# Two transformer layers on one core: the second layer's weights split inside the feed-forward, its last layernorm moved into the next attention

## The chip, the cores and the metric

The kernel runs on one core of one Trainium2 chip. The metric is device microseconds of one execution, as the median of several runs.

## The reference

Four sub-layers follow one another, each with a residual and a layernorm behind it; x is 4 batches of 512 tokens by 512 channels.

```python
x = layernorm(x + attention0(x, wq, wk, wv, wo))        # 32 heads of 16 channels, causal, rotary
x = layernorm(x + ffn0(x, w1, mean_w1, w2, mean_w2, w3, mean_w3))
x = layernorm(x + attention1(x, wq, wk, wv, wo))        # the same with other weights and rotary order
x = layernorm(x + x_times_dequantised(w_idx, absmax) + bias)
# ffn0: W = base + mean|w - base| * sign(w - base);  (silu(x @ W1.T) * (x @ W3.T)) @ W2.T, 1792 wide
```

## The kernel before

Four phases run one after another: `attention_phase` (layer 0), `gated_ffn_phase`, `attention_phase` (layer 1) and `quantised_ffn_phase`. Each is one block: its five engines meet at a barrier at its end, and the next phase's first instructions come behind it. Every product in f32 is made of three matmuls (`product3`, L113 to L115): an operand is split into a high half (a copy to fp32r on ScalarE) and a low half (raw minus high on VectorE), and high by high, high by low and low by high are summed in a bank.

**The attention phase.** A prologue comes ahead of a loop over 142 hand-numbered slots s. In the prologue SP loads the raw weights q, k, v, o (1 MB each) through two buffers `wraw`; `weights_hi` (ScalarE, L659) and `weights_lo` (VectorE, L798) split each whole, 128x2048 at a time. In layer 0 the raw x of batch 0 is split in the same way (L725, L794); in layer 1 the halves of x lie in HBM, and POOL loads them (`load(0)`, L555) behind its own start work, the memsets of `vaug` and `ks` (L526, L528). TensorE then makes eight groups of queries and keys (`queries_keys`, 12 matmuls a group); for each group VectorE applies the rotation (`rope`, L815 to L817), POOL adds (L595), and ScalarE, POOL and VectorE cut the result into three bf16 planes (L670, L559, L674, L803), which SP stores and reads back as stacks of heads. VectorE's prologue also casts the identity and the masks (L827, L828) and holds `weights_lo(2)` behind group 6 and `weights_lo(3)` at its end.

In slot s TensorE makes the scores of head s (L1078, L1084), the transposed scores and exponents of head s - 7 (L1121), a part of the values (L1149) and whatever the functions `qk_at`, `v_at`, `o_at` and `tr_at` put there. The scores of slot s + 1 wait until VectorE's three maxima of slot s (`row_max`, L839) have read the bank. For batch 0 the value projection (`v_at`) stands in slots 0, 2, 4 and 6, one 128-row tile of 12 matmuls in each. Engines run their own instructions in order; what sets the order is this hand-written list.

**The feed-forward phase.** Per batch, FT = 14 steps f of two up-products (24 matmuls), silu on ScalarE, a product and a split on both (L1460, L1464, L1539, L1543), and the down-product of step f - 2 (12 matmuls). Batch 0 is written out; batches 1 to 3 are a hardware loop (`Fori(1, B)`). At a batch's end VectorE adds the residual (L1556) and does the layernorm (L135 to L160), SP stores the rows (L1329); the transposes (L1623), the split of the tiles (L1448, L1549) and their stores (L1335) come behind the first two up-products of the next batch. Behind batch 3 no batch follows, so all of it stands alone at the phase's end:

```python
            with pe.Fori(1, B) as b:
                ...
            transposes(B - 1)
```

Meanwhile POOL dequantises the last phase's weights in pieces (L1398 to L1412) and loads x for the next batch once all up-products of this one are done (L1369).

## Time and profile before

| | |
|---|---|
| median of 3 runs | 1829.83 us (1826.87 to 1831.99) |
| the profiled execution | 1827.34 us, of which its span is 1825.7 us |
| mean granted TensorE clock | 0.94 |
| busy share of the span | PE 85%, VectorE 53%, POOL 45%, ScalarE 39% |
| first attention, up to the barrier | 0 to 615 us |
| feed-forward | 615 to 1136 us |
| second attention | 1136 to about 1742 us |
| quantised feed-forward | to 1825.7 us |

The phases' borders are read from the first instructions behind each barrier. A busy PE counts pipelined matmuls, so a share near 100% says that TensorE had no gap, not that it ran at its peak. Time of an engine off the critical path costs nothing by itself.

### The profile page before, as it was taken

The page shows a single profiled execution, that of the slowest core. Times are in us where ns is not written, and L with a number is a line of the kernel's source. Part 1 is how long each engine was busy: PE and PEld are TensorE (multiplying, and loading weights), DVE is VectorE, ACT ScalarE, POOL GpSimd, SP SyncE. Part 2 cuts the span into 40 slices and gives each one's busy share as a digit, 9 for nine tenths or more (in the row PEclk, how much of TensorE's full clock was granted, in tenths as well). Part 3 has the DMA queues.
Part 4 walks back from the last instruction along what each step waited for, and adds up shares of the span by engine and source line. Part 5 has one row for each costly group of instructions (what it writes and reads, how often), then busy time and mean ns, then how long its engine had stood idle before and what let it go on. Part 6 is the DMA issues. An engine that isn't in the chain of part 4 may idle for free. (4 is left out here: it accounts for less than half of the span.)

```text
span 1825.7 us, 26452 instructions
## 1 busy us (share of the span) xinstructions
PE 1558.3 (85%) x9634; PEld 1054.8 (58%) x9634; DVE 974.2 (53%) x1759; ACT 709.6 (39%) x1018; POOL 827.5 (45%) x1046
## 2 busy tenths in 40 slices
PE   5779999999886889899999994577999999998654
PEld 4445555565553668788788783443555555564343
DVE  6656667576466567411314113565657757666215
ACT  3356646546445344211212111233654644644200
POOL 5236447447444587780853821411532523612132
PEclk9899999999999999999999997788999999999777
DMA  5455655565776533401302203524342462453175
GB/s 200 111 127 132 160 128 157 161 151 155 211 197 186 186 108 105 150 12 58 104 6 75 81 6 97 195 81 105 88 134 67 126 176 74 123 128 97 51 275 184
DMA packets 165140, 226.62 MB, mean 124 GB/s; under 512 B 16800, under 2 KB 126624, under 8 KB 160544
## 3 DMA queue, kind: packets, MB, share of 16 engines
q1 hardware_dynamic: 154048, 188.66, 36.4%
q0 software_dynamic: 5408, 31.46, 5.0%
q10 hardware_dynamic: 5568, 4.98, 0.8%
q8 instruction: 69, 1.13, 0.3%
q14 instruction: 47, 0.39, 0.1%
HBM read 155.06 MB, written 69.21 MB: 123 GB/s over the span
## 5 line engine op out<-in xcount | busy, mean ns | idle before, releaser
L707 ACT ACTIVATE m_a_pt<-banks 128x1280 f32<-128x1280 f32 x256 | 316.8, 1238 | 232.8 <-PE banks L1127 231.4
L839 DVE TENSOR_REDUCE m_a_fm<-banks 128x1 f32<-128x512 f32 (+1 forms) x512 | 278.3, 550 | 136.5 <-PE banks L1084 136.5
L1078 PE MATMUL banks<-m_a_ks,m_a_qs 96*128 96x512 bf16 (+3 forms) x1024 | 255.7, 308 | 33.0 <-DVE m_a_fm L839 22.3
L1121 PE MATMUL banks<-m_a_qs,m_a_ks 99*128 99x512 bf16 (+3 forms) x1024 | 233.1, 306 | 30.3 <-ACT m_a_pt L707 16.4
L839 DVE TENSOR_REDUCE m_a_bm<-banks 128x4 f32<-128x512 f32 x256 | 175.8, 687 | 113.4 <-PE banks L1084 111.8
L1121 PEld LDWEIGHTS banks<-m_a_qs,m_a_ks 99*128 99x128 bf16 x1024 | 91.3, 99 | 204.5 <-issue 86.9
L1149 PE MATMUL banks<-m_a_pt,m_a_vaug 128*17 128x512 f32 (+3 forms) x2048 | 180.8, 449 | 10.4 <-ACT m_a_pt L707 9.0
L113 PE MATMUL banks<-m_x_hi,m_part 128*128 128x512 f32 x448 | 177.1, 395 | 7.9 <-DVE m_pl L1532 6.7
L115 PE MATMUL banks<-m_x_hi,m_part 128*128 128x512 f32 x448 | 175.8, 392 | 0.0
L114 PE MATMUL banks<-m_x_lo,m_part 128*128 128x512 f32 x448 | 175.7, 392 | 0.0
L1084 PE MATMUL banks<-m_a_masks,m_a_identb 128*128 128x128 bf16 (+1 forms) x768 | 173.7, 242 | 0.0
L1127 PE MATMUL banks<-m_a_masks,m_a_identb 128*128 128x128 bf16 (+1 forms) x768 | 173.0, 241 | 0.0
L1539 DVE TENSOR_TENSOR m_f_gate<-banks,m_f_gate 128x512 f32<-128x512 f32 x56 | 38.6, 689 | 245.6 <-ACT m_f_gate L1460 245.5
L1401 POOL TENSOR_SCALAR m_f_code<-m_f_idx 128x256 f32<-128x256 int32 x120 | 144.0, 1200 | 8.7
L1078 PEld LDWEIGHTS banks<-m_a_ks,m_a_qs 96*128 96x128 bf16 x1024 | 90.7, 99 | 94.8 <-issue 43.7
L624 POOL TENSOR_TENSOR m_a_wpiece<-m_a_wpiece 128x256 f32<-128x256 f32 x84 | 62.6, 746 | 169.9 <-DMA m_a_wpiece<-in_mean_w 168.2
L1460 ACT ACTIVATE m_f_gate<-banks 128x512 f32<-128x512 f32 x56 | 33.4, 597 | 254.9 <-PE banks L115 254.8
L567 POOL CAST m_a_mp<-m_a_fm 128x16 bf16<-128x16 f32 x64 | 13.1, 205 | 214.7 <-DVE m_a_fm L940 213.5
L113 PE MATMUL banks<-m_x_hi,m_a_wq_hi 128*128 128x512 f32 x128 | 56.9, 445 | 56.5 <-DMA m_x_lo<-x2t_lo 31.2
L113 PEld LDWEIGHTS banks<-m_x_hi,m_part 128*128 128x128 f32 x448 | 84.8, 189 | 28.9 <-DVE m_pl L1532 7.5
L113 PE MATMUL banks<-m_part,m_f_h_hi 128*128 128x512 f32 x224 | 89.5, 399 | 12.2 <-DVE m_y L1549 11.2
L1403 POOL TENSOR_TENSOR m_f_nw<-m_f_nw,m_f_code 128x256 f32<-128x256 f32 x120 | 92.8, 773 | 10.0
(198 smaller groups left out, 3206.3 us busy)
## 6 DMA issues: line engine op xcount, KB each, us to landing
m_a_qs<-q_planes SPq DMA_DIRECT2D x64, 192.0 KB
m_a_ks<-k_planes SPq DMA_DIRECT2D x64, 192.0 KB
x<-m_y SPq DMA_DIRECT2D x48, 256.0 KB, 2.4
m_a_wpiece<-in_w SPq DMA_DIRECT2D x84, 128.0 KB, 3.3
m_a_wpiece<-in_mean_w SPq DMA_DIRECT2D x84, 128.0 KB, 6.3
m_raw<-in_w SPq DMA_DIRECT2D x21, 512.0 KB, 7.9
...
```

What stands on the lines that cost most here:

```text
L113: eng.matmul(out, lh, rh, start=start, stop=False)
L114: eng.matmul(out, lh, rl, start=False, stop=False)
L115: return eng.matmul(out, ll, rh, start=False, stop=stop)
L707: act.activation(pt[:, G % PTR, :], ps[1][:, 0:SC], ACT.Exp, scale=float(D) ** -0.5).then_inc(exp_done, 1)
L839: dve.tensor_reduce(out, ps[0][:, c0:c0 + n * k].rearrange("p (a k) -> p a k", k=k), AX.X, ALU.max).then_inc(s_read, 1)
L1078: return pe.matmul(ps[0][:, S_AT[i]:S_AT[i] + P * (i + 1)], qs[0:ROWS, q % RING, c0 + i * P:c0 + (i + 1) * P], ks[0:ROWS, q % RING, c0:c0 ...
L1084: return pe.matmul(ps[0][:, a:a + n], identb[:, :], masks[:, 0, 0:n], start=False, stop=True, skip_group_check=True)
L1121: return pe.matmul(ps[1][:, ST_AT[j]:ST_AT[j] + T - P * j], ks[0:rows, q % RING, c0 + j * P:c0 + (j + 1) * P], qs[0:rows, q % RING, c0 + P ...
L1127: return pe.matmul(ps[1][:, a:a + n], identb[:, :], masks[:, 1, 0:n], start=False, stop=True, skip_group_check=True)
L1149: last = pe.matmul(pv[32 * g:32 * g + D + 1, j * P:T], vaug[:, j, G % H, :], pt[:, G % PTR, ST_AT[j]:ST_AT[j] + T - P * j], start=j == 0, ...
L1401: st.inc(pool.tensor_scalar(code[:, n % 2, :], idx[:, :], float(n), value, ALU.is_equal, ALU.mult))
L1403: st.inc(pool.tensor_tensor(nw[:, :], nw[:, :], code[:, n % 2, :], ALU.add))
```

## The change

- **In the feed-forward, batch 3 is written out behind the loop** (`Fori(1, B - 1)`, then `body(B - 1)`). It ends with the last down-product: no add, layernorm, transposes or stores of batch 3 follow. Once its steps 0 to 3 are done (whose weights the places overlap) SP loads the second attention's raw weights q, k and v, and ScalarE and VectorE split them in its steps 7 to 12, two quarters of 128x512 a step. POOL loads the halves of x for the second attention's batch 0 once the last up-product is done, and waits for them in this phase.
- **In the second attention** (`following`) VectorE first adds the residual of the feed-forward's batch 3 from banks 0 to 3. The layernorm of these rows, their stores, transposes, split and tile stores stand in slots 2 to 21. No weights of q, k or v and no x are loaded or split in its prologue.
- **In the first attention** x and the weights q, k, v are split in quarters, each as soon as it is there; the raw values lie where the low half will be. ScalarE issues wq's four loads. The first products wait for each quarter instead of the whole.
- **In both** the output weights are split in slots 12 to 16 instead of the prologue, the casts of the identity and masks go from VectorE to ScalarE, and batch 0's value projection stands in slots 2, 4, 6 and 8. Layer 0 keeps `weight_lo` of v in slots 0 and 1.

The diff, cut to its core:

```diff
+        self.raw_weights = [self.at(f"raw_w{n}", o, [P, KT, C]) for n, o in zip("qkvo", (8192, 24576, 40960, 180224))]
+        self.qkv_hi = [self.at(f"w{n}_hi", 16384 * i, [P, KT, C], F32R) for i, n in enumerate("qkv")]
...
 def v_at(s):
 
-    if 0 <= s < 8:
-        return s // 2 if s % 2 == 0 else None
+    if 2 <= s < 10:
+        return (s - 2) // 2 if s % 2 == 0 else None
...
+def prev_tr_at(s):
+
+    t, r = divmod(s - 13, 2)
+    return t if 0 <= t < TT and r == 0 else None
...
-        xraw = sb("xraw", 188416, [P, KT * T])
-        wraw = [sb("wraw0", 147456, [P, KT * C]), sb("wraw1", 65536, [P, KT * C])]
+        xraw = sb("xraw", 57344, [P, KT, T])
+        wraw = m.raw_weights
+        following = pairs is None
...
             if split_x:
-                load_raw(0, xraw[:, :])
-            for n in range(4):
-                if n >= 2:
-                    sp.wait_ge(w_done, n - 1)
-                sp.dma_start(wraw[n % 2][:, :], wts[n].rearrange("p k c -> p (k c)")).then_inc(w_loaded[n % 2], 16)
-                if n == 1:
-                    sp.dma_start(cosr[:, :], cos_in).then_inc(trig_in, 16)
-                    sp.dma_start(sinr[:, :], sin_in).then_inc(trig_in, 16)
-                    sp.dma_start(ident[:, :], ident_in).then_inc(const_in, 16)
-                    sp.dma_start(at[:, :], mask_in).then_inc(const_in, 16)
+                for k in range(KT):
+                    sp.dma_start(xraw[:, k, :], xt_in[0][0][:, k, :]).then_inc(raw_in[k], 16)
+                load_weight(1)
+            sp.dma_start(cosr[:, :], cos_in).then_inc(trig_in, 16)
+            sp.dma_start(sinr[:, :], sin_in).then_inc(trig_in, 16)
+            sp.dma_start(ident[:, :], ident_in).then_inc(const_in, 16)
+            sp.dma_start(at[:, :], mask_in).then_inc(const_in, 16)
+            if split_x:
+                load_weight(2)
...
+            load_weight(3)
...
+                if following:
+                    if 0 <= s - 9 < TT:
+                        t = s - 9
+                        sp.wait_ge(prev_normed, t + 1)
+                        sp.dma_start(x_in[B - 1, t * P:(t + 1) * P, :], y[:, t, :]).then_inc(prev_rows[t], 16)
+                    t = prev_tr_at(s - 2)
+                    if t is not None:
+                        cols = slice(t * P, (t + 1) * P)
+                        sp.wait_ge(prev_hi, t + 1)
+                        sp.dma_start(xt_in[0][B - 1, :, :, cols],
+                                     y[:, t, :].rearrange("p (k t) -> p k t", k=KT)).then_inc(prev_hi_stored[t], 16)
+                        sp.wait_ge(prev_tile, t + 1)
+                        sp.dma_start(xt_in[1][B - 1, :, :, cols],
+                                     tile_lo(t).rearrange("p (k t) -> p k t", k=KT)).then_inc(prev_lo_stored[t], 16)
...
-            if not split_x:
-                load(0)
...
+                if following and s == 7:
+                    root_of_prev()
...
+            def weight_hi(n, k):
+                act.wait_ge(wq_in[k] if n == 0 else w_in[n], 16)
+                act.activation(w_hi[n][:, k, :], wraw[n][:, k, :], ACT.Copy).then_inc(w_hi_done[n], 1)
...
-                act.wait_ge(xraw_in, 16)
-                act.activation(flat(x_hi), xraw[:, :], ACT.Copy).then_inc(x_hi_done, 1)
-            weights_hi(0)
-            weights_hi(1)
+                for k in range(KT):
+                    act.dma_start(wraw[0][:, k, :], wts[0][:, k, :]).then_inc(wq_in[k], 16)
+                for k in range(KT):
+                    act.wait_ge(raw_in[k], 16)
+                    act.activation(x_hi[:, k, :], xraw[:, k, :], ACT.Copy).then_inc(x_hi_done, 1)
+                    weight_hi(0, k)
+                for k in range(KT):
+                    weight_hi(1, k)
...
+                if n == 2:
+                    act.wait_ge(const_in, 32)
+                    act.activation(identb[:, :], ident[:, :], ACT.Copy).then_inc(consts, 1)
+                    act.activation(flat(masks), at[:, :], ACT.Copy).then_inc(consts, 1)
+                if split_x and 4 <= n < 4 + KT:
+                    weight_hi(2, n - 4)
...
+                if 0 <= s - 12 < KT:
+                    weight_hi(3, s - 12)
...
+            if following:
+                for t in range(TT):
+                    dve.tensor_tensor(y[:, t, :], m.bank(t), y[:, t, :], ALU.add).then_inc(prev_read, 1)
+                dve.wait_ge(prev_read, TT)
             dve.memset(pv[:, :], 0.0).then_inc(consts, 1)
...
+                for k in range(KT):
+                    dve.wait_ge(x_hi_done, k + 1)
+                    dve.tensor_tensor(x_lo[:, k, :], xraw[:, k, :], x_hi[:, k, :].bitcast(F32), ALU.subtract).then_inc(x_split, 1)
+                    weight_lo(0, k)
+                for k in range(KT):
+                    weight_lo(1, k)
...
-                if n == 2:
-                    dve.wait_ge(const_in, 32)
-                    dve.tensor_copy(identb[:, :], ident[:, :]).then_inc(consts, 1)
-                    dve.tensor_copy(flat(masks), at[:, :]).then_inc(consts, 1)
...
-                if n == 6:
-                    weights_lo(2)
             plane_low(6)
             plane_low(7)
-            weights_lo(3)
...
+            def prev_norm(r):
+                st = Steps(dve, prev_steps, 0, 2 * TT)
+                st.n = min(r, TT)
+                if r < TT:
+                    st.inc(dve.bn_stats(stats[:, r, :], y[:, r, :]))
+                elif r == TT:
+                    st.wait()
+                    for t in range(TT):
+                        st.inc(dve.bn_aggr(mv[:, t, :], stats[:, t, :]))
+                    st.wait()
+                    dve.tensor_scalar(small[:, 0, :], mv[:, :, 1], EPS, None, ALU.add).then_inc(prev_asked, 1)
+                elif r >= 6:
+                    t = r - 6
+                    dve.wait_ge(prev_rooted, 1)
+                    dve.tensor_scalar(y[:, t, :], y[:, t, :], mv[:, t, 0:1], small[:, 3, t:t + 1],
+                                      ALU.subtract, ALU.mult).then_inc(prev_normed, 1)
...
+                if following and 0 <= s - 2 < 6 + TT:
+                    prev_norm(s - 2)
+                if split_x and s < 2:
+                    weight_lo(2, 2 * s)
+                    weight_lo(2, 2 * s + 1)
+                if 0 <= s - 13 < KT:
+                    weight_lo(3, s - 13)
...
+                elif part == 0 and following:
+                    pe.wait_ge(rope_read, 3 * GROUPS_QK)
...
-            wait_x(0)
             for n in range(GROUPS_QK):
-                pe.wait_ge(w_done, n % GROUPS_QK % 2 + 1)
                 if n >= 4:
                     pe.wait_ge(rope_read, 3 * (n - 4) + 3)
-                queries_keys(n, range(KT))
+                for k in range(KT):
+                    if split_x and n == 0:
+                        pe.wait_ge(x_split, k + 1)
+                    if split_x and n < 2:
+                        pe.wait_ge(w_done[n], k + 1)
+                    queries_keys(n, (k,))
...
+                t = prev_tr_at(s) if following else None
+                if t is not None:
+                    if t == 0:
+                        pe.wait_ge(v_copied, TT)
+                    else:
+                        pe.wait_ge(prev_tile, t)
+                    pe.wait_ge(prev_normed, t + 1)
+                    for k in range(KT):
+                        last = pe.transpose(pj[:, k * P:(k + 1) * P], y[:, t, k * P:(k + 1) * P], ident[:, :])
+                    last.then_inc(prev_tr, 1)
...
-            with eng.Fori(1, B) as b:
+            with eng.Fori(1, B - 1) as b:
...
-            store_tiles(B - 1)
-            sp.wait_ge(x_stored, 16 * TT * B)
-            sp.wait_ge(xt_stored[0], 64 * B)
-            sp.wait_ge(xt_stored[1], 64 * B)
+            body(B - 1)
+            sp.wait_ge(down_done, FT * (B - 1) + 4)
+            for n in range(3):
+                sp.dma_start(m.raw_weights[n][:, :, :], next_weights[n]).then_inc(next_in[n], 16)
+            sp.wait_ge(x_stored, 16 * TT * (B - 1))
+            sp.wait_ge(res_in, 16 * B)
...
+            pool.wait_ge(up_done, 2 * FT * B - HAD)
+            for half, dst in enumerate((x_hi, x_lo)):
+                pool.dma_start(dst[:, :, :], xt_out[half][0]).then_inc(next_x_in, 16)
             pool.wait_ge(nf4_stored, 32 * KT * C // WIDE)
+            pool.wait_ge(next_x_in, 32)
...
+                    if last_b(b) and 7 <= f < 13:
+                        for c in (2 * (f - 7), 2 * (f - 7) + 1):
+                            act.wait_ge(next_in[c // KT], 16)
+                            act.activation(m.qkv_hi[c // KT][:, c % KT, :], m.raw_weights[c // KT][:, c % KT, :],
+                                           ACT.Copy).then_inc(next_hi, 1)
...
+                if not last_b(b):
+                    add_and_norm(b)
...
-            split_tiles(B - 1)
```

How the instructions stand now is shown at three places. First POOL, from the feed-forward's last pieces (`nf`, the dequantised weights) into the second attention's prologue; `m_x_hi` and `m_x_lo` are the halves of x. Before:

```order
L1411 DMA nf_hi<-m_f_nw_hi 128x256
L1412 DMA nf_lo<-m_f_code 128x256
L1230 UNCONDITIONAL_BRANCH
L1855 ISA
L524 UNCONDITIONAL_BRANCH
L526 MEMSET m_a_vaug 128x128
L528 MEMSET m_a_ks 32x8192
L530 MEMSET m_small 128x4
L555 DMA m_x_hi<-x2t_hi 128x2048
L555 DMA m_x_lo<-x2t_lo 128x2048
L595 TENSOR_TENSOR m_a_pt<-m_a_pt,m_a_work 128x512
```

And now:

```order
L1531 DMA nf_hi<-m_f_nw_hi 128x256
L1532 DMA nf_lo<-m_f_code 128x256
L1552 DMA m_x_hi<-x2t_hi 128x2048
L1552 DMA m_x_lo<-x2t_lo 128x2048
L1343 UNCONDITIONAL_BRANCH
L2000 ISA
L557 UNCONDITIONAL_BRANCH
L559 MEMSET m_a_vaug 128x128
L561 MEMSET m_a_ks 32x8192
L563 MEMSET m_small 128x4
L643 TENSOR_TENSOR m_a_pt<-m_a_pt,m_a_work 128x512
```

The two loads went from behind the memsets of the second attention to before the border of the phases; the first rotation's add (`m_a_pt<-m_a_pt,m_a_work`) now comes right behind the memsets.

Second VectorE at the same border, from the end of the feed-forward to the first rotation (`m_a_cosr`, `m_a_sinr` are its tables). Before:

```order
L1549 TENSOR_TENSOR m_y<-banks,m_y 128x512 x4
L1230 UNCONDITIONAL_BRANCH
L788 UNCONDITIONAL_BRANCH
L790 MEMSET banks 128x512
L798 TENSOR_TENSOR m_a_wq_lo<-m_a_wraw_11469,m_a_wq_hi 128x2048
L798 TENSOR_TENSOR m_a_wk_lo<-m_a_wraw_11470,m_a_wk_hi 128x2048
L815 TENSOR_TENSOR m_a_pt<-banks,m_a_cosr 128x512
```

And now:

```order
L1750 TENSOR_TENSOR m_wv_lo<-m_raw_wv,m_wv_hi 128x512 x2
L1672 TENSOR_TENSOR m_f_gate<-banks,m_f_gate 128x512
L1676 TENSOR_TENSOR m_f_h_lo<-m_f_gate,m_f_h_hi 128x512
L1343 UNCONDITIONAL_BRANCH
L853 UNCONDITIONAL_BRANCH
L857 TENSOR_TENSOR m_y<-banks,m_y 128x512 x4
L859 MEMSET banks 128x512
L886 TENSOR_TENSOR m_a_pt<-banks,m_a_cosr 128x512
```

Only the four residual adds and the memset stand between the border and the first rotation; the weight splits lie among the feed-forward's last steps.

Third VectorE at the end of the prologue of the second attention and in its first slots (L839, now L903, are the maxima of the scores). Before:

```order
L803 TENSOR_TENSOR m_a_pt<-m_a_pt 128x512
L798 TENSOR_TENSOR m_a_wv_lo<-m_a_wraw_11469,m_a_wv_hi 128x2048
L815 TENSOR_TENSOR m_a_pt<-banks,m_a_cosr 128x512
L816 TENSOR_TENSOR m_a_work<-banks,m_a_sinr 64x512
L817 TENSOR_TENSOR m_a_work<-banks,m_a_sinr 64x512
L803 TENSOR_TENSOR m_a_pt<-m_a_pt 128x512 x3
L798 TENSOR_TENSOR m_wo_lo<-m_a_wraw_11470,m_wo_hi 128x2048
L839 TENSOR_REDUCE m_a_fm<-banks 128x1
```

And now:

```order
L886 TENSOR_TENSOR m_a_pt<-banks,m_a_cosr 128x512
L887 TENSOR_TENSOR m_a_work<-banks,m_a_sinr 64x512
L888 TENSOR_TENSOR m_a_work<-banks,m_a_sinr 64x512
L876 TENSOR_TENSOR m_a_pt<-m_a_pt 128x512 x3
L903 TENSOR_REDUCE m_a_fm<-banks 128x1
L903 TENSOR_REDUCE m_a_bm<-banks 128x4
L903 TENSOR_REDUCE m_a_fm<-banks 128x1 x2
L903 TENSOR_REDUCE m_a_bm<-banks 128x4
L903 TENSOR_REDUCE m_a_fm<-banks 128x1 x2
L903 TENSOR_REDUCE m_a_bm<-banks 128x4
L903 TENSOR_REDUCE m_a_fm<-banks 128x1
L969 BN_STATS m_stats<-m_y 128x6
```

Both weight splits of 128x2048 are gone from ahead of the first maximum, and the statistics of the moved layernorm come among the maxima of the first slots.

## Rows read from the trace of the kernel before

**Rows 1.** Whom TensorE waited for: us in total, times, longest.

```profile
PE banks L113 <- DMA m_x_lo<-x2t_lo: 31.2, 1, 31.2
...
PE banks L1078 <- DVE m_a_fm L839: 22.3, 9, 7.2
...
PE banks L113 <- DVE m_a_work L817: 15.7, 2, 7.9
PE banks L113 <- DVE m_a_wq_lo L798: 12.9, 1, 12.9
...
PE banks L1078 <- DMA m_a_ks<-k_planes: 8.4, 3, 4.1
```

**Rows 2.** Stretches: length, busy PE, PEld, DVE, ACT, POOL, granted clock, DMA share, GB/s.

```profile
700.00:740.00 40.00, 40.00 (x178) 33.14 (x177) 22.19 (x21) 12.41 (x17) 36.68 (x38) 1.00 0.12 38
1050.00:1100.00 50.00, 50.00 (x222) 41.41 (x221) 8.86 (x13) 7.85 (x13) 12.22 (x15) 1.00 0.02 5
1111.40:1136.40 25.00, 3.69 (x17) 3.28 (x16) 11.22 (x27) 2.49 (x5) 0.00 (x0) 0.55 0.40 126
1136.40:1154.30 17.90, 0.03 (x1) 0.03 (x1) 5.07 (x3) 3.82 (x2) 8.37 (x5) 0.50 0.96 363
```

**Rows 3.** TensorE in order of time: start us, us, instruction, idle before it.

```profile
1111.03 0.39 PE L115 MATMUL banks<-m_part,m_f_h_lo 128*128 128x512 f32 x1
1119.35 3.68 PE L1623 MATMUL banks<-m_ident,m_y 128*128 128x128 f32 x16 [7.93 <-DVE m_y L160]
1154.27 0.79 PE L113 MATMUL banks<-m_x_hi,m_a_wq_hi 128*128 128x512 f32 x1 [31.25 <-DMA m_x_lo<-x2t_lo]
```

**Rows 4.** POOL in order of time at the same border.

```profile
1136.41 0.32 POOL L526 MEMSET m_a_vaug<- 128x128 f32 x1 [72.47 <-POOLq L1855]
1136.80 6.92 POOL L528 MEMSET m_a_ks<- 32x8192 bf16 x1
...
1144.35 0.56 POOL L555 DMA_DIRECT2D m_x_lo<-x2t_lo  x1
```

**Rows 5.** The barrier's line L1855 on SP: duration ns, first and last start.

```profile
L1855 SPq DRAIN  x1: 7/7/7, 1135.6 to 1135.6; - x1
```

**Rows 6.** DMA issues from 970 to 1100 us: KB each, us to landing.

```profile
m_x_lo<-x1t_lo POOLq DMA_DIRECT2D x1, 1024.0 KB, 7.3
```

**Rows 7.** DMA issues of the whole span: KB each, median us to landing.

```profile
m_a_work<-in_xt SPq DMA_DIRECT2D x12, 256.0 KB, 6.3
...
m_a_xraw<-in_xt SPq DMA_DIRECT2D x1, 1024.0 KB, 4.8
...
m_a_cosr<-in_cos SPq DMA_DIRECT2D x2, 256.0 KB, 8.3
```

**Rows 8.** The page, section 5, the feed-forward's product: busy, mean ns, idle before it.

```profile
L1539 DVE TENSOR_TENSOR m_f_gate<-banks,m_f_gate 128x512 f32<-128x512 f32 x56 | 38.6, 689 | 245.6 <-ACT m_f_gate L1460 245.5
```

**Rows 9.** POOL in order of time: adds of the rotation in both attentions.

```profile
20.70 1.29 POOL L595 TENSOR_TENSOR m_a_pt<-m_a_pt,m_a_work 128x512 f32<-128x512 f32 x1 [12.13 <-DVE m_a_work L817]
...
40.63 1.77 POOL L595 TENSOR_TENSOR m_a_pt<-m_a_pt,m_a_work 128x512 f32<-128x512 f32 x1 [1.10 <-DVE m_a_work L817]
...
1161.54 1.29 POOL L595 TENSOR_TENSOR m_a_pt<-m_a_pt,m_a_work 128x512 f32<-128x512 f32 x1 [16.64 <-DVE m_a_work L817]
```

**Rows 10.** VectorE in order of time: the first attention's prologue, the second's first maximum.

```profile
30.66 1.52 DVE L828 CAST m_a_masks<-m_a_at 128x512 bf16<-128x512 f32 x1
...
45.22 3.23 DVE L798 TENSOR_TENSOR m_a_wv_lo<-m_a_wraw,m_a_wv_hi 128x2048 fp32r<-128x2048 f32 x1
...
57.09 2.29 DVE L798 TENSOR_TENSOR m_wo_lo<-m_a_wraw,m_wo_hi 128x2048 fp32r<-128x2048 f32 x1 [1.11 <-ACT m_wo_hi L659]
59.30 0.68 DVE L839 TENSOR_REDUCE m_a_fm<-banks 128x1 f32<-128x512 f32 x1
...
1200.15 0.68 DVE L839 TENSOR_REDUCE m_a_fm<-banks 128x1 f32<-128x512 f32 x1
```

**Rows 11.** ScalarE in order of time: the first attention's start.

```profile
11.04 1.91 ACT L659 ACTIVATE m_a_wk_hi<-m_a_wraw 128x2048 fp32r<-128x2048 f32 x1 [0.60 <-DMA m_a_wraw<-in_wk]
```

145 lines of the change are left out of this document (96 added, 49 removed).

## The prediction

> **What bounds the kernel now.** I read the waits of TensorE first, then the stretches around its longest wait, then each engine in order of time there. The waits name four places [rows 1]: once 31.2 us for the low half of x in front of the second attention's first product, 12.9 us in front of the first attention's, 15.7 us in two waits for the rotation (L817) in front of the value projection, and 22.3 us in nine waits for the maxima, the longest 7.2. The stretches show that nothing else hides the longest one [rows 2]: from 1111.4 to 1136.4 us TensorE works 3.7 us of 25.0 and VectorE 11.2, and from 1136.4 to 1154.3 us TensorE works nothing while the DMA share is 0.96. In the feed-forward's body (1050 to 1100 us) TensorE has no gap. So what decides there is the chain across the border of the phases, and I follow it: last down-product at 1111.4 us, transposes at 1119.35, first product of the second attention at 1154.27 [rows 3]; the barrier begins at 1135.6 [rows 5], POOL's first memset at 1136.41, and the load of x's low half is issued only behind the 6.92 us memset, at 1144.35 [rows 4]. The rotation's first add on POOL is at 1161.54 [rows 9] and the first maximum at 1200.15 [rows 10]: 50.1 us and 88.7 us behind the last down-product. In the first attention the same two points are at 20.70 and 59.30 us.
>
> **The border of the phases.** All that follows batch 3's last down-product leaves the feed-forward. What remains to wait for is x. POOL issues its loads when the last up-products are done; three down-products of 12 matmuls stand behind those, at 222 matmuls in 50 us [rows 2] 36 x 0.225 = 8.1 us, so the low half is issued (two issues of some 0.55 us [rows 4]) at about 1111.4 - 8.1 + 0.9 = 1104.2 us. It landed 7.3 us after its issue in this phase [rows 6]: 1111.5 us, with the last matmul. Barrier to first instruction took 1136.41 - 1135.6 = 0.8 us [rows 4, 5]. The second attention so starts at 1112.3 us instead of 1136.41. Bounds: beside weight loads the low half took 1154.27 - 1144.35 = 9.9 us [rows 3, 4], so 0 to +2.6 us; I take 0, since no other load runs then.
>
> Now VectorE has four residual adds, a memset and the three steps of rotation 0: eight operations of at most 0.69 us [rows 8], 5.5 us. TensorE's first group needs 12 x 0.225 = 2.7 us, 5.4 at half clock. But POOL still has its memsets, 1136.41 to 1143.8 us before, 7.4 us [rows 4], and they come ahead of its first add. So the memset, hidden until now, is what is late next: first add at 1112.3 + 7.5 = 1119.8 us. **Term 1: 1119.8 - 1161.54 = -41.7 us.** Bounds: beside VectorE's operations a POOL add took 1.77 us instead of 1.29 [rows 9]; the memset stretched so would cost 2.6 us. The rotation's tables, loaded alone now, may take up to their 8.3 us [rows 7]; with 0.9 us of issue and 2.1 of rotation that is 11.3 against 7.5, +3.8 instead of the 2.6. I take 0 for both: that median belongs to loads behind 2 MB of weights.
>
> **The weight splits in the feed-forward** (12 quarters on ScalarE and on VectorE, two in each of six steps, 1.4 us a step on VectorE) lie in idle time: VectorE idles 245.6 / 56 = 4.4 us before each product there [rows 8]. Should that cover be gone, six steps would cost 8 us at most; I take 0. The three raw loads and SP's wait have only the end of the phase behind them.
>
> **The prologue, in both attentions.** From first add to first maximum it took 38.6 us in each [rows 9, 10]. VectorE, which fills this time in order, loses the casts (1.52 and about 0.2), the split of v (3.23), the split of o (2.29) and the wait for it (1.11): 8.3 us [rows 10]. ScalarE gains the casts and, in layer 0, four quarters, which delay a plane or two; I take **term 2: 2 x -8.0 = -16.0 us**, bounds -8.3 and -5 each: what ScalarE now adds in front of the planes (about 2 us) and a POOL add of 1.77 can hold back 3.
>
> **The first attention's start.** Its 3 MB arrive as before: k's weights at 11.04 us [rows 11]. Instead of whole products of 1.91 and 2.29 us, quarters follow each other: ScalarE's first 0.6 us, then VectorE's four at 0.69 end at 14.4, rotation 0 at 16.5 us, since group 0 needs only x and q and is done by then. **Term 3: 16.5 - 20.70 = -4.2 us** [rows 9]; upper bound below, as a rival.
>
> **What is given back in the first slots.** Batch 0's first value tile ran in the shadow of the prologue, while TensorE waited for VectorE; moved to slot 2 it takes the place of the second tile, and one more tile stands at slot 8: 12 x 0.225 = 2.7 us each, **term 4: +5.4 us** for both attentions, at best 0, if TensorE would only have waited for maxima there (22.3 us in nine waits [rows 1]). In layer 0 four quarter splits of v stand behind the maxima of slots 0 and 1, ahead of the first tile: 4 x 0.69, **term 5: +2.8 us**, at best 0. In layer 1 the 16 transposes took 3.68 us at granted clock about 0.5 [rows 2, 3], half of that at full clock: +1.9 us in slots 13 to 19, and about 0.1 us each time for the bank; the statistics, scaling and splits on VectorE (11.2 us [rows 2]) and the row and tile stores behind them on SP lie beside TensorE. **Term 6: +2.0 us**, at most +8, if each of the four tiles makes TensorE wait a copy, a split and the next maximum (2 us). The output weights' eight quarters in slots 12 to 16 cost nothing beside TensorE; uncovered they would be 2.8 us.
>
> **Sum:** -41.7 - 16.0 - 4.2 + 5.4 + 2.8 + 2.0 = -51.7 us. From the profiled execution's 1827.34 us that is 1775.6; the runs' median, 1829.83, stands 2.5 above it, so **1778 us**.
>
> **The rivals.**
> (a) *The handover stays late.* x lands 2.6 us later, the tables hold the first rotation 3.8, the quarters at the start win nothing (4.2): 1778 + 10.6 = 1789 us. For it speaks that loads in this kernel vary from 4.8 to 8.3 us [rows 7]; against it that no load competes at the border. Chance 0.13.
> (b) *Quarter loads are dear.* A 256 KB load took 6.3 us where one of 1024 KB took 4.8 [rows 7]. If four in a queue came one after another, the last would land at 1 + 4 x 6.3 = 26 us and k's weights at 31 instead of 11: +20 us instead of -4.2, 1802 us. Against it: issued at 1 us, x landed at 5.8, and k's weights, two loads further in the same queue, at 11.04 [rows 11], which is 2.6 us a load: loads in one queue overlap their fixed part. Chance 0.03. The Trainium skill, "DMA: Bandwidth & Descriptors", sections on the anatomy of a DMA and on bandwidth, speaks against cutting: DMAs should be batched to 1 MiB or more, as each has about 2.0 us fixed and moves 436 GB/s beside that; an estimate from that page for four quarters in sequence is 10.4 us, with which the end would be near 1788 us. By that rule the 1 MB load should take 4.4 us, and the trace's 4.8 agrees; its 2.6 us for each further one do not bear out the fixed part where loads queue up.
> (c) *Slower: the written-out batch.* Batch 3's 14 x 36 = 504 matmuls no longer come from a loop. If their code came too slowly, each would start later than every 0.225 us; from 0.225 + 51.7 / 504 = 0.328 us on the change loses, and at twice the spacing it costs 113 us: 1891 us. Against it: batch 0 is written out too, and 178 matmuls in 40 us from 700 us on are the same 0.225 [rows 2]. Chance 0.03.
> (d) *The prologue doesn't get shorter, as its end is held by something else:* the scores need the stacks of heads from SP and the DMAs, which TensorE already waited for, 4.1 us at the longest [rows 1]. With VectorE 8 us earlier this wait could come last and take back those 4 us of term 2 in each attention: 1786 us. The first scores stand ready well before the first maximum now, so I give it little by itself: it lies inside the forecast's range.
>
> **How the numbers follow.** The forecast with (d) has 0.81. With terms 4 to 6 at their lower ends (nothing given back, 10.2 us less) and VectorE's full 8.3 us twice the end is 1767 us. The other end takes in (a) and one more lower bound, ScalarE's 3 us: 1793. Left out are (b), (c) and some of the tails, under 2 in 10. A difference of 0.3% (5.5 us) is about what a measurement of this kernel can tell from none. Faster 0.95; slower 0.03 from (c); within 0.3% 0.02, for (c) with a spacing of about 0.33 us.
>
> **What would show it.** Right: TensorE's wait for x's low half is gone, its gap at the border is 1 to 2 us; the second attention begins near 1112 us less the first attention's gain, POOL's first add there 7.5 us later, directly behind the memset; first add to first maximum 30 to 31 us in both; the first attention's first add at 16 to 17 us; written-out batch 3 at 0.225 us a matmul; value tiles on TensorE in slots 2 to 8. Wrong: a new wait of over 3 us for the tables, for prev_tile or for the stacks; a first add in layer 0 later than 20.7 us; wider matmul spacing in batch 3; or a second attention whose slots behind 21 are longer than before.

## The result, and the profile after

The changed kernel takes **1782.41 us** (median of 4 runs, 1780.25 to 1787.6); the kernel before, run beside it, 1830.91 us (4 runs, 1826.87 to 1833.58). The ratio is 0.9752, 95% interval 0.9715 to 0.9788: by it the change saves about 45 us (39 to 52), by the two medians 48.5. The profiled execution took 1782.66 us with a span of 1781.1, against 1827.34 and 1825.7 before, so the pair of traces differs by 44.7 us.

The waits of TensorE after the change (us in total, times, longest), to be laid beside [rows 1]:

```profile
PE banks L1176 <- DVE m_a_fm L903: 26.9, 12, 8.6
...
PE banks L1221 <- DMA m_a_qs<-m_a_mneg: 13.4, 6, 5.1
...
PE banks L116 <- DVE m_wq_lo L863: 10.0, 3, 8.0
...
PE banks L116 <- PEq L2000: 5.0, 1, 5.0
```

The 31.2 us for the second attention's x are gone. In their place stands a wait of 5.0 us whose releaser is no operation and no DMA, but the border of the phases itself (L2000). The line of 13.4 us is TensorE's wait, in front of transposed scores, for the transfer of the negated maxima (`m_a_mneg`, written into rows of q's tile). In total it is hardly longer than before (12.8 us in eight), but some of it now lies at the first transfer of each attention, on which experiment 5 turns. The waits for maxima grew from 22.3 us in nine to 26.9 in twelve: the longest, 8.6 us (7.2 before), is in slot 0 of the first attention, from which the first value tile has moved away. The first attention's first product starts behind a wait of 8.0 us, not 12.9.

The border, TensorE in order of time (start us, us, instruction, idle before it), to be laid beside [rows 3]:

```profile
1113.38 0.39 PE L118 MATMUL banks<-m_part,m_f_h_lo 128*128 128x512 f32 x1
1118.73 0.77 PE L116 MATMUL banks<-m_x_hi,m_wq_hi 128*128 128x512 f32 x1 [4.97 <-PEq L2000]
```

POOL at the same place, beside [rows 4, 9], and its first add in the first attention:

```profile
1105.99 0.56 POOL L1552 DMA_DIRECT2D m_x_lo<-x2t_lo  x1
1118.70 0.32 POOL L559 MEMSET m_a_vaug<- 128x128 f32 x1 [12.15 <-POOLq L2000]
1119.08 6.92 POOL L561 MEMSET m_a_ks<- 32x8192 bf16 x1
1126.06 0.11 POOL L563 MEMSET m_small<- 128x4 f32 x1
1126.12 1.30 POOL L643 TENSOR_TENSOR m_a_pt<-m_a_pt,m_a_work 128x512 f32<-128x512 f32 x1
...
20.81 1.29 POOL L643 TENSOR_TENSOR m_a_pt<-m_a_pt,m_a_work 128x512 f32<-128x512 f32 x1 [12.24 <-DVE m_a_work L888]
```

VectorE's first maximum in each attention, beside [rows 10]:

```profile
51.27 0.69 DVE L903 TENSOR_REDUCE m_a_fm<-banks 128x1 f32<-128x512 f32 x1
...
1156.56 0.68 DVE L903 TENSOR_REDUCE m_a_fm<-banks 128x1 f32<-128x512 f32 x1
```

With the ends of the phases these rows split the 44.7 us. Each line is a difference of two durations, one from each trace:

| part | before | after | difference | forecast |
|---|---|---|---|---|
| first attention, to the clearing of the barrier | 614.2 | 616.0 | +1.8 | -6.7 |
| feed-forward, to the end of its last down-product | 497.2 | 497.8 | +0.6 | 0 |
| last down-product to POOL's first add | 50.1 | 12.35 | -37.8 | -41.7 |
| second attention, first add to first maximum | 38.6 | 30.4 | -8.2 | -8.0 |
| second attention, first maximum to end | 541.6 | 543.4 | +1.8 | +4.7 |
| quantised feed-forward | 84.0 | 81.1 | -2.9 | 0 |

The forecast for the first attention is its share of the terms: -8.0 - 4.2 + 2.7 + 2.8. The border and the second prologue brought 46 us; in the first attention the forecast gain did not appear. The last line is code that the change does not touch: over all 14 traces of this case it took 80.8 to 84.6 us.

### The profile page after: what moved, and what is told of

Read it like the earlier page. It is cut to its first block and busy times, and to the rows that moved or that the text cites. A ratio compares the mean times of both kernels' runs of the same rounds, so it can differ in the third digit from the quotient of the medians.

```text
span 1781.1 us, 26397 instructions
## 1 busy us (share of the span) xinstructions
PE 1560.1 (88%) x9634; PEld 1054.8 (59%) x9634; DVE 971.8 (55%) x1776; ACT 712.4 (40%) x1047; POOL 826.6 (46%) x1051
## 5 line engine op out<-in xcount | busy, mean ns | idle before, releaser
L903 DVE TENSOR_REDUCE m_a_fm<-banks 128x1 f32<-128x512 f32 (+1 forms) x512 | 279.5, 550 | 137.3 <-PE banks L1182 137.3
L1176 PE MATMUL banks<-m_a_ks,m_a_qs 96*128 96x512 bf16 (+3 forms) x1024 | 258.7, 310 | 41.5 <-DVE m_a_fm L903 26.9
L1221 PE MATMUL banks<-m_a_qs,m_a_ks 99*128 99x512 bf16 (+3 forms) x1024 | 233.3, 306 | 27.2 <-DMA m_a_qs<-m_a_mneg 13.4
L903 DVE TENSOR_REDUCE m_a_bm<-banks 128x4 f32<-128x512 f32 x256 | 175.7, 686 | 108.8 <-PE banks L1182 107.3
L1672 DVE TENSOR_TENSOR m_f_gate<-banks,m_f_gate 128x512 f32<-128x512 f32 x56 | 38.6, 690 | 241.0 <-ACT m_f_gate L1584 240.4
L1521 POOL TENSOR_SCALAR m_f_code<-m_f_idx 128x256 f32<-128x256 int32 x120 | 140.0, 1167 | 8.7
L116 PEld LDWEIGHTS banks<-m_x_hi,m_part 128*128 128x128 f32 x448 | 84.7, 189 | 28.0 <-DVE m_pl L1665 6.6
L118 PEld LDWEIGHTS banks<-m_x_hi,m_part 128*128 128x128 f32 x448 | 84.9, 190 | 18.0
```

The lines of the kernel that those rows point to most:

```text
L116: eng.matmul(out, lh, rh, start=start, stop=False)
L118: return eng.matmul(out, ll, rh, start=False, stop=stop)
L903: dve.tensor_reduce(out, ps[0][:, c0:c0 + n * k].rearrange("p (a k) -> p a k", k=k), AX.X, ALU.max).then_inc(s_read, 1)
L1176: return pe.matmul(ps[0][:, S_AT[i]:S_AT[i] + P * (i + 1)], qs[0:ROWS, q % RING, c0 + i * P:c0 + (i + 1) * P], ks[0:ROWS, q % RING, c0:c0 ...
L1221: return pe.matmul(ps[1][:, ST_AT[j]:ST_AT[j] + T - P * j], ks[0:rows, q % RING, c0 + j * P:c0 + (j + 1) * P], qs[0:rows, q % RING, c0 + P ...
L1521: st.inc(pool.tensor_scalar(code[:, n % 2, :], idx[:, :], float(n), value, ALU.is_equal, ALU.mult))
```

## The experiments

Two questions were open: what the 5.0 us at the border are, and where the first attention's gain went. A third was what the remaining steps are worth together. Each kernel is the changed one with the edit shown. Kernels that were run together stood on one chip, beside the kernel before.

**1. Who holds the border.** At the end of a phase each engine runs an instruction DRAIN, and the barrier comes behind the last of them. These are the rows of DRAINs (duration ns, three times; first and last start) after the change:

```profile
L1343 POOLq DRAIN  x1: 3982/3982/3982, 1113.7 to 1113.7; - x1
...
L2000 SPq DRAIN  x1: 7/7/7, 1117.9 to 1117.9; - x1
```

POOL's own DRAIN at the end of the feed-forward's block lasts 3.98 us, and the barrier's DRAIN, which the prediction had read in [rows 5] as the whole price, comes behind it. It was there before too, but at a time when everybody still waited for batch 3's end:

```profile
L1230 POOLq DRAIN  x1: 3818/3818/3818, 1065.8 to 1065.8; - x1
```

So the theory: since POOL itself waits for x (landed at 1113.39), its DRAIN now begins only with the last matmul. Two edits move it. In x_by_sp SP issues and awaits x, so that POOL is through early:

```diff
-            pool.wait_ge(up_done, 2 * FT * B - HAD)
-            (POOL's two loads of x)
-            pool.wait_ge(next_x_in, 32)
 behind SP's wait_ge(res_in, 16 * B):
+            sp.wait_ge(up_done, 2 * FT * B - HAD)
+            for half, dst in enumerate((x_hi, x_lo)):
+                sp.dma_start(dst[:, :, :].bitcast(F32), xt_out[half][0]).then_inc(next_x_in, 16)
+            sp.wait_ge(next_x_in, 32)
```

> The changed kernel with its border loads of x issued and awaited by SP instead of POOL. Theory (POOL's DRAIN holds the barrier): in the changed kernel this DRAIN starts at 1113.65, when POOL's own wait for x is over, and takes 3.98 us. Here POOL has nothing to wait for and drains some 47 us earlier, so the second attention's first POOL instruction starts 0.9 us behind the last down-product (about 1114.7 instead of 1118.70), the rotation's first add at 1122.2 instead of 1126.12, and the kernel takes 1778.4 us (-4.0). Rival (the 4 us belong to the change of phase or to the landing of x, whoever waits): the gap between last down-product and first instruction stays 4.9 us, and the kernel 1782.4 us.

In sp_waits POOL still issues the loads, but SP waits for them:

```diff
-            pool.wait_ge(next_x_in, 32)
 behind SP's wait_ge(res_in, 16 * B):
+            sp.wait_ge(next_x_in, 32)
```

> The changed kernel with the border loads of x still issued by POOL, but awaited by SP alone. Theory D1 (the DRAIN takes 4 us of its own behind any DMA that POOL issued, and doesn't look at the landing): it runs from 1106.6 to 1110.6 beside the last down-products, and the gain is that of SP's loads: 1778.4 us. Theory D2 (the DRAIN ends 4 us behind the landing of POOL's DMAs, 1113.4): nothing is gained, first POOL instruction at 1118.7, 1782.4 us.

In x_by_sp POOL's DRAIN is early again, and the second attention begins 1.48 us behind the start of the last matmul instead of 5.32. POOL's DRAIN, then TensorE and POOL in order of time:

```profile
L1343 POOLq DRAIN  x1: 3818/3818/3818, 1073.0 to 1073.0; - x1
```

```profile
1117.65 0.39 PE L118 MATMUL banks<-m_part,m_f_h_lo 128*128 128x512 f32 x1
1119.17 0.47 PE L116 MATMUL banks<-m_x_hi,m_wq_hi 128*128 128x512 f32 x1 [1.14 <-PEq L2000]
```

```profile
1119.13 0.33 POOL L559 MEMSET m_a_vaug<- 128x128 f32 x1 [47.97 <-POOLq L2000]
1119.52 6.92 POOL L561 MEMSET m_a_ks<- 32x8192 bf16 x1
...
1126.56 1.28 POOL L643 TENSOR_TENSOR m_a_pt<-m_a_pt,m_a_work 128x512 f32<-128x512 f32 x1
```

The first add stands 8.91 us behind the start of the last matmul, 12.74 in the changed kernel: 3.83 us less, nearly the whole DRAIN of 3.98. The step is shown. The total does not show it: 1784.46 us against 1830.07, ratio 0.9751 (0.9716 to 0.9785). In its trace the first attention ended 2.9 us later than in the changed kernel's, and the quantised feed-forward took 3.4 us more, neither of which the edit touches.

The DRAIN of sp_waits is the more telling row:

```profile
L1343 POOLq DRAIN  x1: 9309/9309/9309, 1110.7 to 1110.7; - x1
```

It begins right behind the issue, lasts 9.31 us and ends at 1120.03, 2.0 us behind the landing of x (1118.02). So I read that a DRAIN of POOL behind its own DMAs also waits for them (one trace shows it). Begun 0.2 to 0.3 us after such a landing it took 3.8 to 4.0. That is no fixed price of a phase's end: at the end of the second attention, where POOL's last load had landed some 225 us before, its DRAIN took 0.8 us. What it does in the 4 us no run shows. The first add came 10.49 us behind the last matmul: 2.25 us gained, between what the two readings had asked for. Total 1786.38 us, 0.9772 (0.9734 to 0.981).

The gap has a second effect. In the changed kernel TensorE stands still for 4.97 us, and in the stretch of its first group (length, busy PE, PEld, DVE, ACT, POOL, granted clock, DMA share, GB/s) the clock is down to 0.67; from 1116.1 us it is granted the lower of its two levels for 6.8 us:

```profile
1113.80:1124.00 10.20, 5.27 (x15) 4.21 (x16) 3.16 (x6) 0.00 (x0) 5.25 (x2) 0.67 0.27 84
```

In x_by_sp it stays at 1.00 from 1117.5 to 1127 us. Here that decides nothing, since the memset on POOL ends later than the group anyhow.

**2. The memset that is late next.** The prediction named POOL's 6.92 us memset as what binds once x is early. Halved (with the edit of x_by_sp):

```diff
-            pool.memset(ks[ROWS:P, :, :], 1.0).then_inc(ones_set, 1)
+            pool.memset(ks[ROWS:P, 0:2, :], 1.0).then_inc(ones_set, 1)
 POOL, at n == 1 behind rest(1):
+                    pool.wait_ge(rest_h, 2)
+                    pool.memset(ks[ROWS:P, 2:4, :], 1.0).then_inc(ones_set, 1)
+                    pool.wait_ge(ones_set, 4)
```

> The run x_by_sp with POOL's 6.92 us memset cut in two: half ahead of the rotation, half behind the second plane's rest, in a gap of 3.5 us. Theory (with the DRAIN gone the memset alone sets the first add, at 8.91 us behind the last down-product): the first add of the second attention comes 5.4 to 6.5 us behind it, when the rotation's first step is done (tables landed 2.8 us behind their issue, rotation 2.1), and the first maximum 2.5 to 3.5 us earlier than in x_by_sp. Rival (the tables or the first products end as late as the memset): first add stays at 8.9 us. Total by the theory 2 to 3 us under x_by_sp on an even course, 1779 to 1782 us.

```profile
1119.66 3.51 POOL L561 MEMSET m_a_ks<- 32x4096 bf16 x1
...
1125.01 1.28 POOL L643 TENSOR_TENSOR m_a_pt<-m_a_pt,m_a_work 128x512 f32<-128x512 f32 x1 [1.67 <-DVE m_a_work L892]
```

The first add comes 7.30 us behind the last matmul's start, 1.6 earlier than in x_by_sp, and for the first time it waits: 1.67 us for VectorE's rotation. So the memset was the last to end; VectorE's chain (four residual adds, its own memset and the rotation) ended 1.6 us before it. The first maximum comes 1.6 us earlier too, where 2.5 to 3.5 were expected. Median 1778.93 us against 1829.48, 0.9717 (0.9667 to 0.9766).

**3. What the first attention's edits are worth.** In a0_before the first attention runs the code of before, all else the change:

```diff
-        attention_phase(nc, m, "a0", x, [xt], l0, ...)
+        attention_phase_a0(nc, m, "a0", x, [xt], l0, ...)
 attention_phase_a0, v_at_a0: the functions of before
```

> The changed kernel with the first attention exactly as in the kernel before (whole loads and splits, casts on VectorE, value tiles in slots 0 to 6, o split in the prologue); border, feed-forward and second attention as changed. Theory (the first attention's edits gain nothing by its end, and cost 2 to 5 us of clock and waits: it ended at 614.2 us before, at 616.0, 618.9, 619.5 and 616.8 in four traces with the edits): it ends at 614 to 615 us and the kernel takes 1780 us, within 3 of the changed one. Rival (the prediction's terms 2 to 5: the edits gain 6.7 us): this kernel takes 1789 us.

> The run a0_before again, five rounds beside the changed kernel. Theory (the first attention hands nothing on: its first maximum is 8 us later here, but its slots from 10 on start at the same time): median within 3 us of the changed kernel's. Rival (the prediction's terms 2 to 5 are gained there): 6.7 us slower than the changed kernel.

The first time it took 1790.01 us (0.9771, 0.972 to 0.9822), without the changed kernel beside it. That is the figure of the rival, not of the theory, but in its trace the first attention ended at 624.8 us, 10 us later than the 614 to 615 expected, and lost them behind the eleventh exponential (see the last section). The second time, in five rounds, it took 1789.49 us (6 runs, 1786.27 to 1795.18; 0.9803, 0.9772 to 0.9833) beside the changed kernel's own 1786.38:

> The changed kernel itself once more, on the same chip as the three beside it, for a comparison of small differences. 1782 us; its first attention ends at 616 to 620 us. First transfer of the maxima to first transposed scores: 6.0 to 6.3 us in the first attention, 5.5 to 7.5 in the second.

That one's ratio is 0.9787 (0.976 to 0.9815). The two lie 3.1 us apart, with intervals that overlap: the first attention's edits are worth about 3 us or nothing, where the prediction had 6.7. An estimate from the scatter of the six runs each is -1 to 7 us, so 6.7 is at its edge.

**4. The prologue.** Does an earlier first maximum bring the end forward? slow_prologue puts 12 dependent reductions of 0.69 us (their result is not used) on VectorE behind the last low plane, in both attentions:

```diff
             plane_low(7)
+            for i in range(12):
+                if i:
+                    dve.wait_ge(slow, i)
+                dve.tensor_reduce(mv[:, 0, 0:1], cosr[:, :], AX.X, ALU.max).then_inc(slow, 1)
```

> The changed kernel with 12 more reductions on VectorE (8.3 us, result not used) at the end of the prologue of both attentions, ahead of the first maximum. Theory (the second attention hands an earlier or later first maximum on to its end, the first one takes it in, since transfers and POOL set the slots behind 10): the second attention's end comes 8 us later against its start, the first one's 0 to 3 us later; total 1790 to 1794 us. Rival 1 (both hand it on): 1799 us. Rival 2 (both take it in, and the border alone made the gain): 1782 to 1785 us.

1793.51 us, 0.9809 (0.976 to 0.9858). In the second attention the first maximum came 8.5 us later against the first add. From POOL's first instruction to its end that attention took 588.5 us, 8.2 more than the mean of the eight traces taken until then with the changed second attention or a variant of it (580.3; 577.0 to 582.5). So the delay of its prologue reaches its end, as nearly as one trace can say against a spread of 5.5 us. In the first attention the first maximum came 8.3 us later, at 59.54, but the end at 616.26, where the changed kernel has 616.02. There two things made up for it. The slots up to the eleventh exponential took 56.9 us instead of 61.8, and the rest ran at a clock of 0.98. The second is a matter of the single execution (see the last section); the first is the next question.

whole_loads takes the opposite way in the first attention alone: x and q's weights in one load each, as before, and then k's.

```diff
-                for k in range(KT):
-                    sp.dma_start(xraw[:, k, :], xt_in[0][0][:, k, :]).then_inc(raw_in[k], 16)
+                sp.dma_start(xraw[:, :, :], xt_in[0][0]).then_inc(xraw_in, 16)
+                load_weight(0)
                 load_weight(1)
 ScalarE and VectorE: x's four quarters, then q's four
```

> The changed kernel with x and q's weights loaded in the first attention by one transfer of 1 MB each, on SP, in the order x, q, k; the splits stay in quarters, x's four ahead of q's. Theory (cutting the loads made k's weights land at 15.5 instead of 11.0 us, and that took term 3): k lands near 11, the first add is at 16.3 us instead of 20.8 and the first maximum at 46.8 instead of 51.3. By the theory of the run beside it that gain is not handed on: first attention's end within 3 us, total 1780 to 1783 us. Rival (the order of the splits holds the first add, not the loads): first add stays at 20 to 21 us. Rival 2 (it is handed on): 1778 us.

```profile
10.95 2.19 ACT L709 ACTIVATE m_wk_hi<-m_raw_wk 128x512 fp32r<-128x512 f32 x4 [0.32 <-DMA m_raw_wk<-in_wk]
```

```profile
17.72 1.29 POOL L643 TENSOR_TENSOR m_a_pt<-m_a_pt,m_a_work 128x512 f32<-128x512 f32 x1 [9.15 <-DVE m_a_work L888]
```

k's weights are there at 10.95 us, and the first add comes at 17.72, 3.1 us earlier than in the changed kernel, though not at the 16.3 expected: rotation 0 waits 1.40 us for TensorE's first group.

```profile
15.51 0.69 DVE L886 TENSOR_TENSOR m_a_pt<-banks,m_a_cosr 128x512 f32<-128x512 f32 x1 [1.40 <-PE banks L118]
```

Most of term 3 thus exists if x and q are loaded whole. (The edit also takes q's load from ScalarE's queue back to SP's, so the cut and the second queue are not told apart.) But the eleventh exponential comes at 112.6 us, and the first attention ends at 622.1: in this trace the 3 us do not reach the end. 1788.24 us, 0.9757 (0.9704 to 0.9811).

**5. The first slots.** What do the moved value tiles and the load of o's weights, now issued at the end of the prologue, cost there? The stretch from the first maximum to the eleventh exponential, in the trace of before:

```profile
59.30:111.13 51.83, 42.61 (x297) 24.73 (x298) 30.86 (x65) 20.38 (x39) 12.81 (x28) 0.90 0.46 125
```

and in the changed kernel's:

```profile
51.27:113.10 61.83, 48.09 (x308) 27.64 (x309) 36.05 (x73) 22.61 (x44) 13.23 (x28) 0.86 0.59 152
```

It is 10.0 us longer. TensorE works 5.5 us more in it (the moved tile's matmuls, and a granted clock of 0.86 instead of 0.90) and stands still 4.5 us more. Part of that idle time is the transfer of the first maxima, which ScalarE issues; SP has issued o's 1 MB load just before it, in the changed kernel's trace:

```profile
63.77 0.93 SPq L459 DMA_DIRECT2D m_raw_wo<-in_wo  x1
```

```profile
67.98 1.37 ACTq L750 DMA_DIRECT2D m_a_qs<-m_a_mneg  x1
```

```profile
73.98 0.38 PE L1221 MATMUL banks<-m_a_qs,m_a_ks 99*128 99x512 bf16 x1 [1.38 <-DMA m_a_qs<-m_a_mneg]
```

From issue to the first transposed scores it is 6.00 us; 4.46 in the kernel before. wo_late issues o's load at slot 8:

```diff
-            load_weight(3)
             for s in range(S_END):
+                if s == 8:
+                    sp.wait_ge(st_done, 1)
+                    load_weight(3)
```

> The changed kernel with o's weight load (1 MB) moved from the end of the prologue to slot 8 of SP, behind the first transposed scores. Theory (that load stands in front of the first transfer of the maxima): in the second attention the transfer issued at 1170.99 lands within about 4 us instead of 7.5, TensorE's wait of 2.88 us there goes, and with it the half clock of the next groups (0.95 instead of 1.67 us each, four of them): the second attention is 3 to 5 us shorter; in the first the wait of 1.38 us goes too, which need not reach its end. About 1778.5 us. Rival (the transfer takes 7.5 us by itself, or waits for the planes' stores): waits and time unchanged, 1782.4 us.

```profile
74.88 1.71 SPq L459 DMA_DIRECT2D m_raw_wo<-in_wo  x1
```

```profile
66.93 1.37 ACTq L752 DMA_DIRECT2D m_a_qs<-m_a_mneg  x1
```

```profile
71.40 0.38 PE L1223 MATMUL banks<-m_a_qs,m_a_ks 99*128 99x512 bf16 x1
```

4.47 us again, and first maximum to eleventh exponential is 57.3 us instead of 61.8. Six traces with the quarter loads and o's load in front of the first transfer took 59.5 to 62.2 us for this stretch; the three in which o's load is later, or, as in slow_prologue, issued long before the delayed transfer, 56.9 to 57.3 (wo_late, four, slow_prologue). With x and q whole, where the first maximum is 3 us earlier, the same pair is 64.5 (whole_loads) and 59.4 us (five). The expectation was about the second attention, and there it failed: from issue to first transposed scores it took 5.32 us, no less than the 5.34 of changed_again with o's load in front (7.50 in the changed kernel's first trace), and that attention 580.1 us instead of 581.3, not 3 to 5 less. The total shows no gain either: 1788.99 us, 0.9771 (0.9728 to 0.9814); what wo_late is worth by itself stays open.

v_early puts the value tiles of the second attention back to slots 0 to 6, where nothing of v has to be split first:

```diff
-    if 2 <= s < 10:
-        return (s - 2) // 2 if s % 2 == 0 else None
+    if at <= s < at + 8:                       (at = 0 in the second attention, else 2)
+        return (s - at) // 2 if s % 2 == 0 else None
```

> The changed kernel with the second attention's first value tiles in slots 0, 2, 4 and 6 instead of 2, 4, 6 and 8; the first attention as it was. Theory (term 4: a fifth slot pays for a whole tile): the first tile runs inside TensorE's wait of 4.36 us for the first maximum, 3.5 us of tile go from slot 8, and the second attention is 2.7 us shorter, 1779.7 us in all. Rival (maxima and transfers decide there, and the tile only fills or moves a wait): unchanged, 1782.4 us. If the first tile runs at half clock (5.1 us) it delays slot 1 by 0.7 us.

From first maximum to the third exponential of that attention it took 28.0 us instead of 32.2. But with the tiles in slots 2 to 8 the same stretch took 27.3 to 29.4 us in six other traces (28.5 in changed_again, the same kernel) and 31.0 to 32.2 in four, so the row shows no gain; at the attention's last exponential 0.3 us of it were left. The total, 1785.47 us, 0.9768 (0.9726 to 0.9811), is inconclusive too.

**6. Together.** four is memset_halves (with x_by_sp), v_early and wo_late; five is four with whole_loads.

> The edits of memset_halves, v_early and wo_late together. Theory: 3.8 us from the barrier and 1.6 from the memset are handed on whole by the second attention; the earlier value tiles and the later load of o give it 1.5 to 3 us more: 7 to 8.5 us under the changed kernel beside it, 1774 us, and the first transposed scores start 4.5 us behind the transfer of the maxima in the first attention. Rival (only the border counts): 5.4 us under it, 1777 us. Nothing if the noise of the first attention (614 to 625 us at its end) covers it.

> The run four with the whole loads of whole_loads as well. Theory (the first attention hands nothing on): within 2 us of four, though its first add comes at 17.7 us instead of 20.3 and its first maximum 2.5 us earlier. Rival: 3 us under four.

| kernel (five rounds, one chip, 6 runs each) | median us | ratio to before, 95% |
|---|---|---|
| changed_again | 1786.38 | 0.9787 (0.976 to 0.9815) |
| a0_before_again | 1789.49 | 0.9803 (0.9772 to 0.9833) |
| four | 1778.24 | 0.974 (0.9714 to 0.9767) |
| five | **1769.22** | 0.9698 (0.9671 to 0.9726) |

four is 8.1 us below the changed kernel, as expected of the sum of its parts; its trace does not show that sum. At the border it has 3.6 of the 5.4 us: x, now issued by SP, landed at 1114.88, 0.77 us behind the end of the last matmul (1114.11), and rotation 0 then waited 1.32 us for TensorE's first group. So x is what is late next in that trace. Its first attention ended 5.9 us earlier than changed_again's, its feed-forward took 4.1 us more. five is 9.0 us below four, and it is the fastest kernel of this study; but the theory had allowed 2. The earlier first add is shown in its trace (17.77 against 20.15 us in four's), and with it a first maximum 3.1 us earlier. The rest is not explained: the first attention even ended 1.5 us later than four's. What five's trace gains lies at the border (first add 7.13 us behind the last matmul's start, 9.12 in four), in the second attention behind its first maximum (537.5 against 542.4 us), and above all in the feed-forward, whose code is the same in both (start, length, busy PE, PEld, DVE, ACT, POOL, clock, DMA share, GB/s; five, then four):

```profile
613.90:1109.00 495.10, 474.71 (x2080) 389.47 (x2080) 188.19 (x264) 119.50 (x176) 291.77 (x324) 0.98 0.27 92
```

```profile
612.40:1113.70 501.30, 478.73 (x2079) 392.37 (x2080) 186.56 (x264) 119.66 (x176) 291.65 (x324) 0.97 0.27 90
```

One trace of each can't say whether the six runs differ for these reasons.

## Why the prediction held, and where it did not

The total came out as forecast (1782.41 us against 1778, inside the range), but by errors that partly cancel; that it lies so near is in part luck. By the profiled executions it was 7.0 us off (a difference of 51.7 forecast, 44.7 measured): 8.5 us of gain too much in the first attention, 3.9 at the border and 0.6 in the feed-forward, against 2.9 too little behind the second attention's first maximum, 2.9 in code that the change does not touch and 0.2 in the prologue. Three of its signs came out against it: the gap at the border is 5.0 us and not 1 to 2, the first attention's first add is not at 16 to 17 us, and it is later than 20.7, which was named as a sign of being wrong. (The upper end of its range comes to 1792 by its own parts, 1778 + 10.6 + 3, and not to 1793; nothing hangs on it.)

- **Term 1, the border: right in its mechanism, mis-sized by 3.9 us.** x came in time, and the memset on POOL was what bound: the first add stands directly behind it, 7.42 us after the first instruction (7.5 forecast), and memset_halves frees it. "Barrier to first instruction took 0.8 us" held as well: SP's DRAIN starts at 1117.89, POOL's first memset at 1118.70. The step that failed is that the barrier would come with the landing of x: it came 4.50 us behind it (1113.39). [Rows 5] show SP's DRAIN of 7 ns alone; ahead of it stands POOL's own, of 3.8 to 4.0 us, which lay hidden before. Moving the wait for x to POOL put it on the path; x_by_sp takes it off again.
- **Term 2, the prologues: right up to the first maximum.** First add to first maximum is 30.46 us in the first attention and 30.44 in the second (30 to 31 forecast). That the second one's reaches the end is borne out by slow_prologue. In the first attention it reached the first maximum (51.27 against 59.30 us) and not the end. Rival (d) fell: the stacks did not take any of it back.
- **Term 3, the first attention's start: wrong.** Forecast 16.5 us for the first add, measured 20.81, and 20.70 before. "Its 3 MB arrive as before" failed:

```profile
m_a_xraw<-in_xt SPq DMA_DIRECT2D x4, 256.0 KB, 7.5
m_raw_wq<-in_wq ACTq DMA_DIRECT2D x4, 256.0 KB, 7.7
...
m_raw_wk<-in_wk SPq DMA_DIRECT2D x1, 1024.0 KB, 12.1
```

These are the DMA issues of the first 25 us (KB each, median us to landing). The first quarter of x came no earlier than the whole 1 MB had before: ScalarE starts on it at 5.93 us, and started at 5.83 in the kernel before.

```profile
5.83 1.91 ACT L725 ACTIVATE m_x_hi<-m_a_xraw 128x2048 fp32r<-128x2048 f32 x1 [3.58 <-DMA m_a_xraw<-in_xt]
```

The last quarter of x is there at 12.6 us, the last of q at 13.2, and k's weights at 15.52 instead of 11.04 [rows 11]. Of these 4.5 us, 1.5 are the later issue behind four quarters (3.41 instead of 1.89 us), 3.0 the longer way to landing (12.1 instead of 9.1):

```profile
5.93 0.63 ACT L779 ACTIVATE m_x_hi<-m_a_xraw 128x512 fp32r<-128x512 f32 x1 [1.22 <-DMA m_a_xraw<-in_xt]
...
12.57 0.63 ACT L779 ACTIVATE m_x_hi<-m_a_xraw 128x512 fp32r<-128x512 f32 x1 [0.55 <-DMA m_a_xraw<-in_xt]
...
15.52 2.19 ACT L709 ACTIVATE m_wk_hi<-m_raw_wk 128x512 fp32r<-128x512 f32 x4 [1.63 <-DMA m_raw_wk<-in_wk]
```

VectorE's four quarters of k end at 18.6 us, and rotation 0 stands behind them in VectorE's order:

```profile
16.19 2.50 DVE L863 TENSOR_TENSOR m_wk_lo<-m_raw_wk,m_wk_hi 128x512 fp32r<-128x512 f32 x4 [1.57 <-ACT m_wk_hi L709]
18.60 0.69 DVE L886 TENSOR_TENSOR m_a_pt<-banks,m_a_cosr 128x512 f32<-128x512 f32 x1
```

What the finer split won, the later landing took. It won less than forecast, too: the prediction had group 0 of TensorE done by 14.4 us, but before as in whole_loads its products are what rotation 0 waits for (3.21 and 1.40 us). So the price of rival (a) for the start, "the quarters at the start win nothing", came about, through rival (b) in a small form: quarters over two queues cost 4.5 us over 3 MB, not the 20 of a strict sequence. The Trainium skill, "DMA: Bandwidth & Descriptors", sections on the anatomy of a DMA and on bandwidth, says to batch DMAs to 1 MiB or more; by its rule the cut had to cost time. Traces agree in direction: k's weights at 15.52 us with quarters, 10.95 and 11.04 without. The end near 1788 us was estimated from figures that the page gives for loads issued by GpSimd (POOL here), where these come from SP and ScalarE; it asked for a first add far behind 20.7 us, and the trace has 20.81.

- **Terms 4 and 5 in the first attention: mis-sized.** 5.5 us were forecast to be given back there. From the first maximum to the eleventh exponential three traces with the old first attention took 51.8, 52.9 and 53.9 us; six with the changed one (after, x_by_sp, sp_waits, v_early, memset_halves, changed_again) 59.5 to 62.2, mean 61.1: 8.2 us. The 2.7 us a tile were taken at full clock, while the clock in that stretch was 0.86. And a term was missing: o's load, issued at the end of the prologue, stands in front of the first transfer of maxima. Without that, wo_late, four and slow_prologue have 4.2 us more than the old code. How much of this reaches the end of the attention is not shown.
- **Terms 4 and 6 in the second attention: of the forecast size, within a wide spread.** 4.7 us were forecast. From the first maximum to the 16th exponential, behind which the moved work is done, it took 71.3 us before and 73.5 to 77.7 in the eight traces with this second attention unaltered: 2.2 to 6.4 us. To the end of the attention the pair has 1.8, but there the traces spread from 537.5 to 547.2 us. The slots behind are not longer, which the prediction had named as a sign of being wrong: 432.6 us from the 16th to the last exponential before, 427.5 to 433.1 in these eight.
- **The written-out batch: right.** Its matmuls come at 50/222 = 0.225 us, as in the loop; rival (c) fell:

```profile
1052.00:1102.00 50.00, 50.00 (x222) 41.42 (x221) 15.76 (x24) 13.45 (x24) 13.10 (x16) 1.00 0.02 6
```

The busy times of VectorE and ScalarE in it (15.8 and 13.5 us of 50) also contain the weight splits: they lie beside TensorE, as forecast. Of rival (a)'s other prices, a late handover came about as well, though not through x or the tables, which landed 2.6 and 2.8 us behind their issue.

What stays open: why the first attention's end hardly moves with its first maximum (48.2 to 59.5 us over the traces, eleventh exponential 107.6 to 116.4), and why five gains 9 us over four.
